# Two decoder layers on eight cores: first expert products and two value projections as single f32 products

## The chip, the cores and the metric

The kernel runs on all 8 NeuronCores of one Trainium2 chip. The batch of 32 sequences is cut into eight parts of 4 sequences, and every core runs the same program on its own part, without talking to the others. The metric is device time in microseconds (us) of the slowest core.

## The reference

Two decoder layers, each of three blocks with a residual sum and a layer norm behind each block. The model width D is 128 and a sequence has S = 128 tokens. What matters here is the two value projections and the expert blocks:

```python
# layer 0: rotary attention, windowed cross attention, experts (one of 8, gelu)
for e in range(n_experts):                     # 8 experts, F = 512
    h = jax.nn.gelu(t @ w1[e] + b1[e])         # first product
    y = h @ w2[e] + b2[e]                      # second product
    out = jnp.where(routes == e, y, out)
# layer 1: attention over levels, cross attention with box features, experts (two of 8, relu)
qkv = x @ w_qkv.T                              # its value third: first value projection
v = (values @ Wv.T + bv)                       # cross attention: second value projection
h = jax.nn.relu(jnp.einsum('td,edh->eth', xf, w1) + b1[:, None, :])
y = jnp.einsum('eth,ehd->etd', h, w2) + b2[:, None, :]
```

Every expert is computed for every token; the gates then weigh the results. All inputs and weights are f32.

## The kernel before, in words

**Staging.** A core holds its 512 tokens in SBUF as x_all (tokens on partitions) and xT_all (features on partitions). Six phases follow each other and overlap: rope, cross0, experts0 (layer 0), levels, cross1, experts1 (layer 1). A table written out by hand, SCHEDULE (line 48), gives for each of 24 slots which phase does which of its batches; each slot has four quarters, and `run` (line 2334) walks the table once for every engine. So each engine has a fixed order of instructions, and semaphores tie the engines together. Besides the six phases the table has `geometry` (box features for cross1, mostly on DVE), `split0` and `split1`, and `values0` and `values1`. All loads are issued by SP in one fixed order (lines 2272 to 2309).

**The expert blocks.** Tokens go in tiles of 256 (TB, two sequences). One quarter is one expert on one tile, called a step here: 2 tiles by 8 experts are 16 steps in each layer, 32 in all. In a step PE does `hidden` (line 1458), the first product: four chunks of 128 hidden units, each 128 x 256 in PSUM. ACT then applies bias and gelu or relu (line 1536). PE does `values` (line 1475), the second product, for the step before, in eight products of 128 x 128 (line 1483). DVE adds the gated bias (line 1615) and the gated result (line 1627).

**The splits.** A first product is three f32r products (lines 1470 to 1472): high weights by high x, high weights by low x, low weights by high x. The high part is an ACT copy into an f32r tile; the low part is the difference. For the weights, ACT makes the high part (line 1410) and POOL the low part (line 1418), 128 x 1024 at a time, four times in a layer. For x, ACT makes the high part (`high`, line 1509) and DVE the low part (`low`, line 1546), 128 x 256, once for each tile; `low` stands ahead of the gate's steps (`choose`) in DVE's order. PE waits for both low parts ahead of `hidden`.

**The value projections.** In levels and in cross1 they are made in the same way by `three_products` (line 178; its three products are lines 181 to 183), two products of 128 x 512 for each of 4 sequences. Their weights are split by `value_weights` (ACT line 165, POOL line 172), the context by lines 1270 (ACT) and 1301 (POOL), the levels' x by lines 1989 (ACT) and 2067 (DVE). The value projection of cross0 is already a single f32 product (line 944).

**Loads.** First-product weights come in pairs of experts, 512 KB each, into a ring of two places; from the third pair on, SP waits until POOL has read an old pair (line 1386).

Of the kernel before, what the change touches and what calls it, by code (L numbers as in the profile page):

```python
# [7 lines left out]
F32 = mybir.dt.float32  # L8
BF16 = mybir.dt.bfloat16
F32R = mybir.dt.float32r  # L10
# [8 lines left out]
S = 128  # L19
# [44 lines left out]
    (("levels", 3), ("values1", 0), ("cross1", -1)),  # L64
    (("cross1", 0), ("levels", 4), ("split1", 0)),
    (("cross1", 1), ("split1", 1)),
    (("cross1", 2), ("split1", 2)),
    (("cross1", 3), ("experts1", -1), ("split1", 3)),
# [7 lines left out]
class Core:  # L76


    def __init__(self, nc, stack, dram):
# [21 lines left out]
        self.att_w = [self.sb(f"att_w{n}", [128, H * 64]) for n in "qk"]  # L101
        with ExitStack() as first:


            self.att_w.append(self.sb("att_wv", [128, H * 64], stack=first))
            self.late_mem = self.sb("late_mem", [128, 4 * H * 64], stack=first)

        self.wv_low = [self.sb("wv_low0", [128, H * 64], F32R)]  # L110
        self.sb("late_wqk_place", [128, 2 * H * 64])
        self.wv_low.append(self.sb("wv_low1", [128, H * 64], F32R))
        self.sb("late_wo_place", [128, H * 64])
        self.wv_high = self.sb("wv_high", [128, H * 64], F32R)
# [14 lines left out]
        self.s_wv = [self.sem("wv_loaded0"), self.sem("wv_loaded1")]  # L129
        self.s_wvh = self.sem("wv_high_ready")  # L130
        self.s_wvl = self.sem("wv_low_ready")
# [19 lines left out]


def value_weights(core, layer, old_read=()):

    raw = (core.att_w[2][:, :], core.late_w[2])[layer]

    def scalar(act):
        def quarter(k, g):  # L160
            if g == 2 * (1 - layer):
                act.wait_ge(core.s_wv[layer], 16)
                for read in old_read:
                    act.wait_ge(*read)
                act.activation(core.wv_high[:, :], raw, ACT.Copy).then_inc(core.s_wvh, 1)
        return quarter

    def gpsimd(pool):
        def quarter(k, g):
            if g == 2 * (1 - layer):  # L170
                pool.wait_ge(core.s_wvh, layer + 1)
                pool.tensor_tensor(core.wv_low[layer][:, :], raw, core.wv_high[:, :].bitcast(F32), ALU.subtract)\
                    .then_inc(core.s_wvl, 1)
        return quarter
    return Phase(scalar=scalar, gpsimd=gpsimd)


def three_products(pe, out, left, right):

    (lh, ll), (rh, rl) = left, right  # L180
    pe.matmul(out, lh, rh, start=True, stop=False)
    pe.matmul(out, ll, rh, start=False, stop=False)
    return pe.matmul(out, lh, rl, start=False, stop=True)
# [622 lines left out]
def cross_phase(core, st, layer, x_before, xT_before, router, emb=None, scratch=None, rest_free=None):  # L806
# [20 lines left out]
    w_loaded = (core.late_loaded, 48) if boxes else (core.att_loaded, 64)  # L827
# [21 lines left out]
    if boxes:  # L849
# [12 lines left out]
        c_parts = [sb(f"cT_{part}", [128, NB * S], F32R) for part in ("high", "low")]  # L862
        s_ch, s_cl = sem("c_high_ready"), sem("c_low_ready")
# [31 lines left out]
    def load_weights(sp):  # L895
        if boxes:
            sp.dma_start(wv, dram[w + "_wv"]).then_inc(core.s_wv[1], 16)
        for t, n in zip((wq, wk) if boxes else (wq, wk, wv), "qkv"):
            sp.dma_start(t, dram[f"{w}_w{n}"]).then_inc(w_loaded[0], 16)
        sp.dma_start(wo, dram[w + "_wo"].rearrange("(c p) n -> p c n", p=128)).then_inc(w_loaded[0], 16)  # L900
# [12 lines left out]
    def tensor(pe):  # L913
# [9 lines left out]
        def project(b, part, banks):  # L923
# [5 lines left out]
            for k in banks:  # L929
# [281 lines left out]
    def scalar(act):  # L1211
# [51 lines left out]
        def quarter(k, g):  # L1263
            b = B0 + k
            now, last, older = 0 <= k < NB, 0 <= k - 1 < NB, k >= 2
            if k <= -2:
                if (k, g) == (-3, 2):

                    act.wait_ge(*rest_free)
                    act.activation(c_parts[0][:, :], core.cT_all[:, :], ACT.Copy).then_inc(s_ch, 1)  # L1270
                return
# [25 lines left out]
    def gpsimd(pool):  # L1297
        def quarter(k, g):
            if (k, g) == (-3, 3):
                pool.wait_ge(s_ch, 1)  # L1300
                pool.tensor_tensor(c_parts[1][:, :], core.cT_all[:, :], c_parts[0][:, :].bitcast(F32), ALU.subtract)\
                    .then_inc(s_cl, 1)
            if g == 0 and k >= 2:
                tail.rsqrt(pool, B0 + k - 2)
        return quarter
# [7 lines left out]
class Experts:  # L1313
# [6 lines left out]
    def __init__(self, core):  # L1320
# [3 lines left out]
        self.w1 = sb("experts_w1", [128, 2, 2 * F])  # L1324
        self.w1h = sb("experts_w1_high", [128, E // 2, 2 * F], F32R)
        self.w1l = sb("experts_w1_low", [128, E // 2, 2 * F], F32R)
# [5 lines left out]
        self.xh = sb("experts_x_high", [128, 2, TB], F32R)  # L1332
        self.xl = sb("experts_x_low", [128, 2, TB], F32R)
# [18 lines left out]
        self.s_w1h = sem("w1_high_ready")  # L1352
        self.s_w1l = sem("w1_low_ready")
        self.s_xh = sem("x_high_ready")
        self.s_xl = sem("x_low_ready")
# [26 lines left out]
    def load_w1(self, sp, layer, pair):  # L1382
        n = E // 2 * layer + pair
        if n >= 2:

            sp.wait_ge(self.s_w1l, n - 1)
        sp.dma_start(self.w1[:, n % 2, :].rearrange("p (e f) -> p e f", e=2),
                     self.core.dram[f"f{layer}_w1"][2 * pair:2 * pair + 2].rearrange("e p f -> p e f"))\
            .then_inc(self.s_w1[n % 2], 16)
# [9 lines left out]

    def split(self, layer):  # L1400

        def scalar(act):
            def quarter(k, g):
                n = E // 2 * layer + k
                if g == 1:
                    act.wait_ge(self.s_w1[n % 2], 16 * (n // 2 + 1))
                    if layer > 0:

                        act.wait_ge(self.s_h, 2 * E * HALVES * layer)
                    act.activation(self.w1h[:, k, :], self.w1[:, n % 2, :], ACT.Copy).then_inc(self.s_w1h, 1)  # L1410
            return quarter

        def gpsimd(pool):
            def quarter(k, g):
                n = E // 2 * layer + k
                if g == 2:
                    pool.wait_ge(self.s_w1h, n + 1)
# [1022 lines left out]
```

## Time and profile before

| | us |
|---|---|
| three runs, median | 409.92 |
| lowest and highest of them | 406.09, 438.71 |
| profiled execution, its own time | 406.3 |
| its span, slowest core (3) | 404.5 |
| spans of the eight cores | 398.4 to 404.5 |
| busy on that core: PE | 356.9 (88%) |
| DVE | 287.7 (71%) |
| ACT | 215.3 (53%) |
| POOL | 64.8 (16%) |

The profile is one execution of the program; its rows are those of core 3. A busy PE is not PE at its peak, since the ends of pipelined matmuls are modelled; starts are better to count with than durations. One f32 product leaves two records, one f32r product leaves one. Times of a row count from the first instruction of the span; the rest of the execution's own time (1.8 us) lies around the span.

### The profile page before, as it was taken

Reading aid. Unit: us, or ns where it says so; the run is one execution under the profiler, and the core shown is the slowest. Engines: PE = TensorE matmul, PEld = TensorE weight load, DVE = VectorE, ACT = ScalarE, POOL = GpSimd, SP = SyncE. Lnnn points to the kernel's source line nnn. Section 1 sums busy time; section 2 is a strip of 40 time slices with the busy share of each in tenths; the row PEclk is TensorE's granted clock in tenths of the full one; section 3 lists DMA queues with packets and bytes.
Section 4 is the critical chain, followed back from the end, with each engine's and each line's share of the span. In section 5 each row is a group of like instructions: output and inputs, shape, how many; then the busy total and the mean of one; then the engine's idle time right before and its main releaser. Section 6 shows DMA issues by size and latency. Waiting matters only on the chain.

```text
span 404.5 us, 9322 instructions; the slowest of 8 cores (398.4 to 404.5 us)
## 1 busy us (share of the span) xinstructions
PE 356.9 (88%) x3627; PEld 311.3 (77%) x3627; DVE 287.7 (71%) x751; ACT 215.3 (53%) x573; POOL 64.8 (16%) x106
## 2 busy tenths in 40 slices
PE   6799988887779797999799898899998977999994
PEld 3356676675569796999799898788888867999994
DVE  3679657879557788977769989637677788435634
ACT  1577465675767275647714245345465564634541
POOL 0000210122004230312104042203020231000000
PEclk9999998999889999999859798879999999999999
DMA  7891000012700140000476000002940000000000
GB/s 191 275 228 29 2 0 2 0 54 64 177 2 1 27 132 1 2 2 4 175 245 157 3 2 3 1 2 59 242 103 15 2 3 0 2 2 2 14 2 13
DMA packets 20795, 22.62 MB, mean 56 GB/s; under 512 B 3216, under 2 KB 15760, under 8 KB 20752
## 3 DMA queue, kind: packets, MB, share of 16 engines
q1 hardware_dynamic: 20752, 22.03, 20.3%
q8 instruction: 29, 0.48, 0.5%
q14 instruction: 14, 0.11, 0.1%
HBM read 19.66 MB, written 2.36 MB: 54 GB/s over the span
## 4 chain that ended last, share of the span: by engine, by line
PE 60%; DVE 27%; ACT 6%; issue 5%; DMA 1%; POOL 0%; SPq 0%; POOLq 0%; DVEq 0%; ACTq 0%
PE bank L1483 12%; PE bank L936 5%; PE bank L981 4%; PE bank L960 3%; PE bank L1470 3%; ACT probs_mem L1251 3%; PE bank L1867 3%; PE bank L1471 3%; PE bank L1848 3%; PE bank L1472 3%; PE bank L1006 3%; PE bank L1017 2%; PE bank L991 2%; PE bank L570 2%; DVE levels_probsT L2097 2%
## 5 line engine op out<-in xcount | busy, mean ns | idle before, releaser
L1536 ACT ACTIVATE experts_hidden<-bank,experts_b 128x256 f32<-128x256 f32 x128 | 50.2, 476 | 30.3 <-PE bank L1472 29.8
L1483 PE MATMUL bank<-experts_w,experts_hidden 128*128 128x128 f32 x512 | 62.4, 276 | 1.7 <-DVE experts_acc L1627 1.5
L1483 PEld LDWEIGHTS bank<-experts_w,experts_hidden 128*128 128x128 f32 x512 | 59.5, 191 | 2.3 <-ACT experts_hidden L1536 2.2
L1627 DVE SCALAR_TENSOR_TENSOR experts_acc<-bank,experts_gates,experts_acc 128x128 f32<-128x128 f32 x64 | 19.5, 347 | 33.8 <-PE bank L1483 32.5
L1470 PE MATMUL bank<-experts_x_high,experts_w_high 128*128 128x256 f32 x128 | 38.4, 300 | 4.5 <-DVE experts_x_low L1546 2.6
L1237 ACT ACTIVATE ctx_mem<-bank 128x512 f32<-128x512 f32 x32 | 19.3, 604 | 34.9 <-PE bank L991 34.9
L1471 PE MATMUL bank<-experts_x_low,experts_w_high 128*128 128x256 f32 x128 | 35.7, 279 | 0.0
L1472 PE MATMUL bank<-experts_x_high,experts_w_low 128*128 128x256 f32 x128 | 35.7, 279 | 0.0
L1470 PEld LDWEIGHTS bank<-experts_x_high,experts_w_high 128*128 128x128 f32 x128 | 24.1, 188 | 6.1 <-issue 5.9
L1117 DVE TENSOR_REDUCE cross_top<-bank 128x4 f32<-128x512 f32 x32 | 20.5, 682 | 7.5 <-PE bank L960 7.4
L1249 ACT ACTIVATE probs_mem<-bank,cross_top 128x128 f32<-128x128 f32 x64 | 18.5, 392 | 13.1 <-DVE cross_top L1117 13.1
L1251 ACT ACTIVATE probs_mem<-bank,cross_top 128x128 f32<-128x128 f32 x64 | 22.8, 383 | 4.6 <-DVE cross_top L1117 4.6
L1418 POOL TENSOR_TENSOR experts_w_low<-experts_w,experts_w_high 128x1024 fp32r<-128x1024 f32 x8 | 19.2, 2408 | 37.4 <-ACT experts_w_high L1410 37.4
L1471 PEld LDWEIGHTS bank<-experts_x_low,experts_w_high 128*128 128x128 f32 x128 | 24.1, 189 | 0.0
L1472 PEld LDWEIGHTS bank<-experts_x_high,experts_w_low 128*128 128x128 f32 x128 | 24.1, 188 | 0.0
L1615 DVE SCALAR_TENSOR_TENSOR experts_acc<-experts_b,experts_gates,experts_acc 128x128 f32<-128x128 f32 x56 | 23.0, 452 | 0.6
L991 PE MATMUL bank<-ident,probs_mem 128*128 128x128 f32 x128 | 21.0, 289 | 2.3 <-ACT ctx_mem L1237 1.3
L1129 DVE TENSOR_TENSOR probs_mem<-probs_mem,cross_inv 128x512 f32<-128x512 f32 x32 | 22.2, 693 | 1.1
L960 PE MATMUL bank<-kT_mem,qT_mem 64*128 64x128 f32 x256 | 20.8, 306 | 2.1 <-ACT probs_mem L1251 2.1
L1867 PE MATMUL bank<-val_mem,levels_probsT 128*128 128x68 f32 x128 | 18.4, 303 | 4.1 <-DVE ctx_mem L2123 2.1
L960 PEld LDWEIGHTS bank<-kT_mem,qT_mem 64*128 64x128 f32 x256 | 17.5, 206 | 5.5 <-issue 4.9
L1867 PEld LDWEIGHTS bank<-val_mem,levels_probsT 128*128 128x128 f32 x128 | 17.8, 219 | 5.0 <-issue 4.7
(257 smaller groups left out, 811.3 us busy)
## 6 DMA issues: line engine op xcount, KB each, us to landing
experts_w<-in_f_w SPq DMA_DIRECT2D x8, 512.0 KB, 6.8
experts_w<-in_f_w SPq DMA_DIRECT2D x16, 256.0 KB, 6.3
box_features<-late_mem SPq DMA_DIRECT2D x2, 1024.0 KB, 4.8
cross_feats<-box_features SPq DMA_DIRECT2D x16, 128.0 KB, 4.8
experts_b<-in_f_b SPq DMA_DIRECT2D x2, 512.0 KB, 8.3
att_wq<-in_x_wq SPq DMA_DIRECT2D x1, 512.0 KB, 9.0
att_wk<-in_x_wk SPq DMA_DIRECT2D x1, 512.0 KB, 9.8
att_wv<-in_x_wv SPq DMA_DIRECT2D x1, 512.0 KB, 10.5
```

The lines of the kernel that those rows point to most:

```text
L960: mm = pe.matmul(bank_s[odd][:, i * S:(i + 1) * S], qT[r:r + HD, par, c, :], kT[r:r + HD, par, c, :], start=True, stop=True)
L991: mm = pe.transpose(bank_p[:, i * S:(i + 1) * S], probs[:, g, i, :], core.ident[:, :])
L1117: v.tensor_reduce(top[:, g % 2, :], bank_s[g % 2][:, :].rearrange("p (h n) -> p h n", h=HG), AX.X, ALU.max, negate=True).then_inc(s_top, 1)
L1129: v.tensor_tensor(probs[:, g, :, :], probs[:, g, :, :], inv[:, g, :].rearrange("p (h a) -> p h a", a=1) .broadcast_to([128, HG, S]), ALU.m ...
L1251: ins = act.activation(probs[:, g, i, :], at, ACT.Exp, bias=minus_top, accum_out=sums[:, g, i:i + 1])
L1470: pe.matmul(hidden_chunk(c), wh, xh, start=True, stop=False)
L1471: pe.matmul(hidden_chunk(c), wh, xl, start=False, stop=False)
L1472: mm = pe.matmul(hidden_chunk(c), wl, xh, start=False, stop=True)
L1483: mm = pe.matmul(y_half(i)[:, t * D:(t + 1) * D], self.hid[:, i % 2, c, t * S:(t + 1) * S], self.w2[:, e, c, :], start=(c == 0), stop=(c = ...
L1536: act.activation(self.hid[:, i % 2, c, :], hidden_chunk(c), func, bias=self.b1[:, layer, e, c:c + 1]).then_inc(self.s_a, 1)
L1615: ins = v.scalar_tensor_tensor(out=at, in0=self.b2[:, e * D:(e + 1) * D], scalar=self.gates[:, tile % 2, t, e:e + 1], in1=from_, op0=ALU.m ...
L1867: mm = pe.matmul(bank_o[g % 2][:, i * VW:(i + 1) * VW], probsT[:, X, h // 2, :], val[:, b % 2, h, :], start=True, stop=True)
```

## The change

The high and low parts are gone, and so are the two phases that made them. The first products of the experts and the value projections of levels and cross1 read x and the weights as loaded, as one f32 product in the place of three f32r products. The first-product weights of both layers now have places of their own (all pairs of both layers), so SP no longer waits ahead of their loads, and PE waits for all four pairs of a layer at its first step. The three attention weights of levels and of cross1 load in the order q, k, v and are waited for together.

```diff
 SCHEDULE
-    (("rope", 5), ("cross0", 1), ("geometry", 5), ("split0", 0)),
-    (("rope", 6), ("cross0", 2), ("geometry", 6), ("split0", 1)),
+    (("rope", 5), ("cross0", 1), ("geometry", 5)),
+    (("rope", 6), ("cross0", 2), ("geometry", 6)),
...
 value_weights, three_products, Experts.split: removed
...
 cross_phase
-    w_loaded = (core.late_loaded, 48) if boxes else (core.att_loaded, 64)
+    w_loaded = (core.late_loaded, 64) if boxes else (core.att_loaded, 64)
...
-                elif boxes:
-                    pe.wait_ge(s_cl, 1)
-                    pe.wait_ge(core.s_wvl, 2)
-                    mm = three_products(pe, bank_j(b, k)[:, :], [t[:, c0:c0 + S] for t in c_parts],
-                                        [t[:, k * 512:(k + 1) * 512] for t in (core.wv_high, core.wv_low[1])])
                 else:
                     mm = pe.matmul(bank_j(b, k)[:, :], core.cT_all[:, c0:c0 + S], wv[:, k * 512:(k + 1) * 512],
                                    start=True, stop=True)
...
 Experts.load_w1
-        n = E // 2 * layer + pair
-        if n >= 2:
-
-            sp.wait_ge(self.s_w1l, n - 1)
-        sp.dma_start(self.w1[:, n % 2, :].rearrange("p (e f) -> p e f", e=2),
+        sp.dma_start(self.w1[:, layer, 2 * pair:2 * pair + 2, :],
...
 Experts.layer, tensor
             def hidden(tile, e, i):
-                pe.wait_ge(self.s_w1l, E // 2 * layer + e // 2 + 1)
                 if e == 0:
-                    pe.wait_ge(self.s_xl, tile + 1)
-                xh, xl = self.xh[:, tile % 2, :], self.xl[:, tile % 2, :]
+                    pe.wait_ge(tail.x_moved, tail_batches + HB * (tile % HALVES + 1))
...
                     for c in (2 * half, 2 * half + 1):
-                        cs = slice((e % 2) * F + c * 128, (e % 2) * F + (c + 1) * 128)
-                        wh, wl = self.w1h[:, e // 2, cs], self.w1l[:, e // 2, cs]
-                        pe.matmul(hidden_chunk(c), wh, xh, start=True, stop=False)
-                        pe.matmul(hidden_chunk(c), wh, xl, start=False, stop=False)
-                        mm = pe.matmul(hidden_chunk(c), wl, xh, start=False, stop=True)
+                        mm = pe.matmul(hidden_chunk(c), self.w1[:, layer, e, c * 128:(c + 1) * 128],
+                                       tokens(core.xT_all, tile), start=True, stop=True)
...
                 if first:
                     pe.wait_ge(self.s_small, 16 * 3)
+                    pe.wait_ge(self.s_w1[layer], 16 * E // 2)
...
 Experts.layer, scalar and vector: high() and low() and their calls removed
...
 levels_phase
-                    pe.wait_ge(s_xl, b + 1)
-                    pe.wait_ge(core.s_wvl, 1)
-                    mm = three_products(pe, bank_j[k][:, :], [t[:, :] for t in x_parts],
-                                        [t[:, k * 512:(k + 1) * 512] for t in (core.wv_high, core.wv_low[0])])
+                    mm = pe.matmul(bank_j[k][:, :], xT_in[:, par, :], wv[:, k * 512:(k + 1) * 512],
+                                   start=True, stop=True)
...
-                    pe.wait_ge(core.lev_loaded, 48)
+                    pe.wait_ge(core.lev_loaded, 64)
```

## Rows read from the trace of the kernel before

**Rows 1.** The page, chain that ended last: share of the span by engine.

```profile
PE 60%; DVE 27%; ACT 6%; issue 5%; DMA 1%; POOL 0%; SPq 0%; POOLq 0%; DVEq 0%; ACTq 0%
```

**Rows 2.** Windows: stretch, length, busy PE, PEld, DVE, ACT, POOL, PEclk, DMA, GB/s.

```profile
199.00:262.00 63.00, 58.60 (x994) 54.59 (x994) 52.58 (x146) 23.14 (x51) 16.07 (x31) 0.80 0.29 86
339.00:405.00 66.00, 57.42 (x510) 56.36 (x510) 32.81 (x134) 28.35 (x73) 3.27 (x8) 0.99 0.02 5
```

**Rows 3.** Chain in order of time, one late step: start, us on the chain, what.

```profile
379.51 1.78 PE bank L1483 x16
381.30 0.12 PE bank L1470
...
382.70 1.34 PE bank L1483 x12
```

**Rows 4.** Timeline of PE, products 512 wide: start, us, line, tiles, shapes, records.

```profile
96.06 1.88 PE L944 MATMUL bank<-att_wv,cT_all 128*128 128x512 f32 x4
97.78 0.28 PE L456 MATMUL bank<-cross_router_w,xT_all 128*128 128x8 f32 x2
...
173.27 0.39 PE L181 MATMUL bank<-wv_high,levels_xT_in_high 128*128 128x512 f32 x1
...
173.97 0.28 PE L1470 MATMUL bank<-experts_x_high,experts_w_high 128*128 128x256 f32 x1
```

**Rows 5.** Instructions of four split lines: count, ns min/median/max, first and last start.

```profile
L1410 ACT ACTIVATE experts_w_high<-experts_w x8: 1045/1071/1132, 74.8 to 330.2; 128x1024 fp32r<-128x1024 f32 x8
L1418 POOL TENSOR_TENSOR experts_w_low<-experts_w,experts_w_high x8: 2346/2378/2637, 80.0 to 331.4; 128x1024 fp32r<-128x1024 f32 x8
L1509 ACT ACTIVATE experts_x_high<-xT_all x4: 408/433/471, 117.7 to 367.0; 128x256 fp32r<-128x256 f32 x4
L1546 DVE TENSOR_TENSOR experts_x_low<-xT_all,experts_x_high x4: 414/417/424, 118.2 to 368.6; 128x256 fp32r<-128x256 f32 x4
```

**Rows 6.** Instructions of four DVE lines, columns as in the group before.

```profile
L304 DVE TENSOR_SCALAR late_mem<-late_mem x2: 675/1466/2256, 76.3 to 93.6; 64x1024 int32<-64x1024 int32 x2
L319 DVE TENSOR_SCALAR late_mem<-late_mem x2: 683/1604/2525, 136.2 to 148.8; 128x1024 f32<-128x1024 f32 x2
L1615 DVE SCALAR_TENSOR_TENSOR experts_acc<-experts_b,experts_gates,experts_acc x56: 318/347/2468, 127.4 to 398.2; 128x128 f32<-128x128 f32 x56
L2105 DVE COPY levels_probsT<-levels_fineT x8: 218/220/1791, 190.3 to 255.9; 32x128 f32<-32x128 f32 x8
```

**Rows 7.** Timeline of POOL, two splits in a row, with the idle before.

```profile
127.34 4.76 POOL L1418 TENSOR_TENSOR experts_w_low<-experts_w,experts_w_high 128x1024 fp32r<-128x1024 f32 x2 [5.05 <-ACT experts_w_high L1410]
```

**Rows 8.** Timeline of PE, pieces with an idle time before them (in brackets).

```profile
99.99 2.02 PE L1017 MATMUL bank<-att_wo,ctxT_mem 128*128 128x128 f32 x16 [1.44 <-DVE logits_all L462]
...
118.80 0.36 PE L1470 MATMUL bank<-experts_x_high,experts_w_high 128*128 128x256 f32 x1 [1.70 <-DVE experts_x_low L1546]
...
133.11 2.02 PE L1483 MATMUL bank<-experts_w,experts_hidden 128*128 128x128 f32 x16 [1.50 <-DVE experts_acc L1627]
...
136.39 2.02 PE L1017 MATMUL bank<-att_wo,ctxT_mem 128*128 128x128 f32 x16 [1.14 <-DVE logits_all L462]
...
152.57 0.36 PE L1470 MATMUL bank<-experts_x_high,experts_w_high 128*128 128x256 f32 x1 [0.91 <-issue]
...
161.12 0.30 PE L1794 MATMUL bank<-ident,x_all 128*128 128x128 f32 x1 [1.02 <-DVE x_all L1643]
...
198.68 1.24 PE L1867 MATMUL bank<-val_mem,levels_probsT 128*128 128x68 f32 x8 [1.98 <-issue]
...
342.40 1.09 PE L1006 MATMUL bank<-ctx_mem,val_mem 128*64 128x128 f32 x16 [1.54 <-DVE probs_mem L1106]
```

**Rows 9.** Waits of SP's queue: who for whom, us in total, times, longest.

```profile
SPq L1387 <- POOL experts_w_low L1418: 138.8, 4, 64.3
```

**Rows 10.** Cores: span and mean granted clock, the slowest and the fastest.

```profile
core 3: 404.5 us, clock 0.949
...
core 4: 398.4 us, clock 0.965
```

More of the change, by code:

```diff
@@ L9 @@
 BF16 = mybir.dt.bfloat16
-F32R = mybir.dt.float32r
 I32 = mybir.dt.int32
@@ L63 @@
     (("levels", 2),),
[L64 to L68, printed above, removed]
+    (("levels", 3), ("cross1", -1)),
+    (("cross1", 0), ("levels", 4)),
+    (("cross1", 1),),
+    (("cross1", 2),),
+    (("cross1", 3), ("experts1", -1)),
     (("experts1", 0), ("cross1", 4)),
@@ L99, in __init__ @@
         self.att_wo = self.sb("att_wo", [128, H * 64 // 128, D])
[L101 to L114, printed above, removed]
+        self.att_w = [self.sb(f"att_w{n}", [128, H * 64]) for n in "qkv"]
+        self.late_mem = self.sb("late_mem", [128, 4 * H * 64])
         self.late_w = [self.late_mem[:, i * H * 64:(i + 1) * H * 64] for i in range(3)]
@@ L150, in take_banks @@
         return self.freed, rank
[L153 to L183, printed above, removed]
 def claim(engine, before, *banks):
@@ L803, in rope_phase, with cross_phase @@
     return phase
-def cross_phase(core, st, layer, x_before, xT_before, router, emb=None, scratch=None, rest_free=None):
+def cross_phase(core, st, layer, x_before, xT_before, router, emb=None, scratch=None):
     dram = core.dram
@@ L895, in load_weights @@
     def load_weights(sp):
[L896 to L898 removed]
+        for t, n in zip((wq, wk, wv), "qkv"):
             sp.dma_start(t, dram[f"{w}_w{n}"]).then_inc(w_loaded[0], 16)
@@ L1398, in load_w2 @@
                 .then_inc(self.s_w2, 16)
[L1400 to L1417, printed above, removed]
-                    pool.tensor_tensor(self.w1l[:, k, :], self.w1[:, n % 2, :], self.w1h[:, k, :].bitcast(F32),
-                                       ALU.subtract).then_inc(self.s_w1l, 1)
-            return quarter
-        return Phase(scalar=scalar, gpsimd=gpsimd)
     def layer(self, layer, tail, tail_batches):
@@ L1505, in scalar @@
         def scalar(act):
-            def high(tile):
-                act.wait_ge(tail.x_moved, tail_batches + HB * (tile % HALVES + 1))
-                act.activation(self.xh[:, tile % 2, :], tokens(core.xT_all, tile), ACT.Copy).then_inc(self.s_xh, 1)
             def exponentials(tile):
@@ L1522, in quarter @@
                         act.wait_ge(self.s_small, 16 * 3)
-                        high(tile + 1)
                         exponentials(tile + 1)
@@ L1531, in quarter @@
                         act.preload_act_table(func)
-                elif e == E - 1 and i % STEPS < STEPS - 1:
-                    high(tile + 1)
                 for c in range(FC):
@@ L1543, in vector @@
         def vector(v):
-            def low(tile):
-                v.wait_ge(self.s_xh, tile + 1)
-                v.tensor_tensor(self.xl[:, tile % 2, :], tokens(core.xT_all, tile),
-                                self.xh[:, tile % 2, :].bitcast(F32), ALU.subtract).then_inc(self.s_xl, 1)
             def choose(tile, part):
@@ L1653, in quarter @@
                         v.wait_ge(self.s_small, 16 * 3)
-                        low(tile + 1)
                         choose(tile + 1, 0)
@@ L1658, in quarter @@
                     choose(tile, 1)
-                if e == E - 1 and not last:
-                    low(tile + 1)
                 if not first:
@@ L1714, in levels_phase @@
     ctx, ctxT = core.ctx_mem, core.ctxT_mem
-    wq, wk = core.att_w[0:2]
+    wq, wk, wv = core.att_w
     wo = core.att_wo
@@ L1722, in levels_phase @@
     xT_in = sb("xT_in", [128, 2, S])
-    x_parts = [sb(f"xT_in_{part}", [128, S], F32R) for part in ("high", "low")]
     top = sb("top", [128, 2, 16])
@@ L1774, in load_weights @@
             sp.wait_ge(*read)
-        sp.dma_start(core.att_w[2][:, :], dram["a1_wv"]).then_inc(core.s_wv[0], 16)
-        for t, n in zip(core.att_w, "qk"):
+        for t, n in zip(core.att_w, "qkv"):
             sp.dma_start(t[:, :], dram[f"a1_w{n}"]).then_inc(core.lev_loaded, 16)
@@ L1981, in move_in @@
             act.activation(xT_in[:, b % 2, :], bank_x[:, (b % 2) * S:(b % 2 + 1) * S], ACT.Copy).then_inc(s_xe, 1)
-        def high(b):
-            act.wait_ge(s_xe, b + 1)
-            if b > 0:
-                for k in range(2):
-                    act.wait_ge(s_prj[k], FILLS * b)
-            act.activation(x_parts[0][:, :], xT_in[:, b % 2, :], ACT.Copy).then_inc(s_xh, 1)
         def exponentials(b, X):
```

44 lines of the change are left out of this document (5 added, 39 removed), and 2 rows, old and new, of the table SCHEDULE.

## The prediction

> **What bounds the kernel now.** I read the chain of waits first. PE carries 60% of it and DVE 27%, ACT and POOL next to nothing [rows 1]. So work taken off ACT and POOL counts only where PE or DVE waits for it, and work added on PE counts at once where PE is the bound. The windows then separate two kinds of stage. From 339 to the end PE has 57.4 us of work in 66 and DVE half of that: PE bounds it. From 199 to 262 PE and DVE are both nearly full, and the clock granted to PE is 0.80 of 2.4 GHz, so part of that stretch runs at 1.2 GHz [rows 2]. Third, the idle times of PE, each with what ended it, show where it waits for others: most of them end with DVE [rows 8].
>
> **The price of a first product.** In a late step PE never waits. The second product begins at 379.51 and takes 1.78 us for 16 records; the first product runs from 381.30 to 382.70, which is 1.40 us for 12 f32r records of 256 columns; the period is 3.19 us [rows 3]. So an f32 record of 128 columns costs 1.78/16 = 0.111 us. The trace holds no f32 record of 256 columns, but two neighbours: 128 columns at 0.111, and 512 columns at (97.78 - 96.06)/4 = 0.430 us, in cross0's value projection [rows 4]. In a straight line between them 256 columns cost 0.111 + 0.319/3 = 0.217 us. The bounds are half of the wide one, 0.215, and twice the narrow one, 0.222. Four chunks are eight records: 1.74 us, against 1.40. Each step gains **0.33 us of PE work** (0.31 to 0.37), and 32 steps 10.6 us.
>
> The Trainium skill (FP8 and Floating Point Precision, TensorE Precision Notes) has a rule that speaks against the change more strongly: a true f32 product is four passes through the array, high and low parts all crossed, where the split needs three. Taken alone it makes the first product 1.40 x 4/3 = 1.87 us, 0.47 more in each step. By the rule the last stage below would be 2.1 us longer and the time 411.2. The rows disagree a little, since an f32r record of 256 columns takes 0.117 us and not half of an f32 one; I go by them.
>
> **The price of a value projection.** Three f32r products 512 wide take 173.97 - 173.27 = 0.70 us; two f32 records take 0.86 [rows 4]. That is 0.16 more for each of 2 x 4 x 2 = 16, or 2.6 us. PE is given 13.2 us in all.
>
> **What is taken away.** ACT loses 8 copies of 1.07 us and 4 of 0.43, POOL 8 subtractions of about 2.4, DVE 4 of 0.42 [rows 5], and the like for the value projections. ACT and POOL time as such is worth nothing, by the chain. But POOL's subtractions have a second price. While two of them run, from 127.34 to 132.10 [rows 7], DVE's L1615 takes 2.4 us twice, against a median of 0.35. L304 takes 2.26 against 0.68, L319 2.53 against 0.68 and L2105 1.79 against 0.22 [rows 6], each beside one of POOL's splits, with an end just behind POOL's. These delays, 4.1 + 1.6 + 1.8 + 1.6 us, go with the splits.
>
> **The sum, stage by stage** (span of 404.5 us; shifts of PE's order against now).
>
> To 118. L304's delay sits in front of the logits that L1017 waits for, 1.44 us at 99.99 [rows 8]. I take 1.2, since the transposes ahead of L1017 end a little before: **-1.2** (0 to -1.4). The two weight copies of ACT in this stage cost nothing: ACT waits for PE or DVE behind each. Without that cover they would cost 1.07 each.
>
> 118 to 161. Five waits of PE stand here, 1.70 + 1.50 + 1.14 + 0.91 + 1.02 = 6.3 us [rows 8], and ten first products bring 3.3. The 1.70 is the wait for x's low part. Without it the next in line is ACT's last exponentials of cross0, which hold PE's banks until just before `high` starts at 117.7 [rows 5]; so PE starts at 117.8, 1.0 earlier. The 1.50 is the wait for L1627, behind L1615's 4.1 of delay: it goes whole. The 0.91 is the second tile's low part, behind L319's delay: it goes whole as well. The other two stay in part, since what follows them is paced by ACT (a table load and the first gelu of the tile) and DVE (the norm before 161.12), and these chains start earlier by DVE's delays and by `low`, which stood ahead of `choose`. Followed from step to step this gives **-2.2** at 161.12. The bounds: no wait shrinks, +3.3; all of them vanish, -3.0.
>
> 161 to 199. Six first products and three value products add 2.0 + 0.5. Now PE waits 1.98 us before 198.68, behind DVE's transposes and last sums [rows 8]; these absorb what PE is late, up to 2.0. DVE's own start depends on PE's scores in part. I take **+1.0** (0 to +2.5).
>
> 199 to 262. Five value products add 0.8; two of them stand ahead of a wait for DVE and are hidden, three are not (+0.5). The low parts of the levels' x leave DVE (-0.2). The delay of L2105, 1.6, lies ahead of the last batch's context, but PE reaches that product only 0.7 earlier. **-0.4** (-1.8 to +0.8).
>
> 262 to 339. Six value products, each ahead of a copy that DVE waits for: **+1.0** (0 to +1.0). The four weight splits here delay no DVE instruction, as L304, L319, L1615 and L2105 are none of this stage, and ACT's copies lie in its waits; if they did not, 0.2 to 0.4 more would come back.
>
> 339 to 342. PE waits 1.54 at 342.40 for L1106, and L1106 stands behind `low` on DVE [rows 8]: **-0.4** (-1.5 to +0.3), and the first product of the first tile hides in what is left of the wait.
>
> 342 to the end. 15 first products, with PE bound throughout and no cover [rows 2]: **+5.0** (4.7 to 5.6).
>
> Sum: -1.2 - 2.2 + 1.0 - 0.4 + 1.0 - 0.4 + 5.0 = +2.8. The span goes from 404.5 to 407.3. The profiled execution took 406.3, 1.8 more than its span: **409.1 us**. The median of the three runs shown is 409.92 and their lowest 406.09, so the profiled one lies near the low end, and the sum keeps to it. The ends of the bounds give 13.5 more and 3.0 less: 419.8 and 403.3.
>
> **Queues.** SP waited 138.8 us in four places for POOL's splits [rows 9], and the loads behind them in its order are layer 1's: box features and second-product weights. Those have waits of their own (PE's box products, the end of layer 0's experts), which end no earlier, so they land no earlier; the weight pairs land long before use. The new wait for all four pairs comes with a wait for second-product weights already there; layer 1's last pair is issued right behind these, at a price of under one transfer, which idle DMA queues before 339 hide. If that cover were gone, the first step of layer 1 would be late by one transfer. The later value weights of cross1 are in one group with the others and land in the same burst.
>
> **Rivals.**
>
> *PE bounds every step (slower).* Place: both expert blocks. If PE's order is what decides at 133, 152 and 198 too, and DVE's freed time only turns into DVE waiting, then the 13.2 us stay, less the 1.0 and 0.4 of waits that name the low parts: +11.8, 418.1 us. For it: PE's share of the chain. Against it: four of five idle times before 161.12 end with DVE [rows 8]. It decides from 8.1 us (2%, about what a measurement of this kernel can tell from no change), that is if less than 5.1 of the 13.2 is paid back. Chance 0.20, of it 0.18 beyond 2%.
>
> *The clock moves.* Cores with the same program differ by 6.1 us, with mean clocks of 0.949 and 0.965 [rows 10]; the lower level is granted in the thin stretches, 199 to 262 above all [rows 2]. Shifted by some us, and with longer products there, the slowest core may get as little of it as core 4 has: 409.1 - 6.1 = 403.0 us; or as much more the other way, 415. Nothing in the rows says which. Chance 0.17, of it 0.02 faster by more than 2%.
>
> *Width is free (faster).* If records of 256 columns ran at the pace of the f32r ones, 0.117, bound by the load of weights that each record has, the first product would take 0.94 and a step lose 0.47; the last stage would give -7 instead of +5, and the time would be about 397. Against it: 512 columns cost 0.430, in proportion to the width [rows 4]. Chance 0.05, faster by 2%. It is also the case in which the change would not do to PE what I say it does.
>
> *The forecast.* PE pays in the last stage, DVE's relief pays back before it: 409.1, by itself 405 to 413. Chance 0.58.
>
> **How the numbers follow.** The time is the forecast's, 409 rounded. The range 403 to 418 takes in the clock's side and most of the first rival and leaves out "width is free" (0.05), the top of the first rival (about 0.08) and the clock's extremes (about 0.04). Beyond 2% faster: 0.05 + 0.02 = 0.07. Slower: 0.18. Within 2%: 0.75.
>
> **What the profile after would show.** Eight records for a first product and a period of 3.5 us in the late steps; 3.2 or less would prove the price wrong, 3.65 the page's rule right. No L1615 near 2.4 us and no L304 over 0.7. PE's wait at 133 gone, its first product at about 116.6 in the span's own time; PE's wait before the first product of levels' context (now 1.98) shorter; box features landing as before. The prediction is wrong if the late steps stay at 3.2, if the experts of layer 0 end later than 198.7, or if the lower clock covers more or less of 199 to 262 than now.

## The result and the profile after

| | before | after |
|---|---|---|
| median time, 20 executions each | 405.44 us | 409.02 us |
| ratio, 95% interval | | 1.0088, 1.0069 to 1.0107 |
| profiled execution, and its span | 406.3, 404.5 us | 408.11, 406.3 us |
| mean span of a core, over the executions that the ratios use (before: those of the first set of experiments) | 400.4 us | 403.7 us |
| mean granted clock of the same | 0.9596 | 0.9595 |
| PE, DVE, ACT, POOL busy | 356.9, 287.7, 215.3, 64.8 us | 364.6, 274.7, 206.4, 39.1 us |

The changed kernel is 0.9% slower: 13 us of DVE, 9 of ACT and 26 of POOL are gone, PE has 7.7 us more, and the median is 3.6 us higher. (The 7.7 is no test of the forecast's 13.2 us of PE work: busy time contains modelled ends and depends on the clock, so prices are read from starts.) Ratios leave out executions in which the chip held some cores at the lower clock for long; in the second set of experiments below these were most, so of that set no time is used, and three of its kernels were timed again.

The page's chain that ended last, by engine. In [rows 1] PE had 60% and DVE 27%.

```profile
PE 68%; DVE 18%; ACT 7%; issue 4%; DMA 1%; POOL 0%; SPq 0%; POOLq 0%; DVEq 0%; ACTq 0%
```

The chain in order of time, late steps of layer 1 (start, us on the chain, what), against [rows 3]:

```profile
377.96 1.73 PE bank L1365 x8
379.69 1.78 PE bank L1377 x16
381.47 1.73 PE bank L1365 x8
```

A first product is eight records in 1.73 us, 0.216 each, where the three f32r products took 1.40; the second product is unchanged at 1.78. The period is 381.47 - 377.96 = 3.51 us against 3.19.

The timeline of PE, with the idle time before a piece in brackets, against [rows 8]. The two rows without brackets answer to the waits at 133.11 and 152.57 there:

```profile
114.89 1.97 PE L1365 MATMUL bank<-xT_all,experts_w 128*128 128x256 f32 x8 [1.08 <-ACT probs_mem L1193]
...
128.82 1.95 PE L1377 MATMUL bank<-experts_w,experts_hidden 128*128 128x128 f32 x16
...
131.63 2.02 PE L959 MATMUL bank<-att_wo,ctxT_mem 128*128 128x128 f32 x16 [0.74 <-DVE logits_all L413]
...
151.43 1.99 PE L1365 MATMUL bank<-xT_all,experts_w 128*128 128x256 f32 x8
...
156.24 0.30 PE L1669 MATMUL bank<-ident,x_all 128*128 128x128 f32 x1 [1.02 <-DVE x_all L1525]
...
194.97 1.80 PE L1740 MATMUL bank<-val_mem,levels_probsT 128*128 128x68 f32 x8 [1.98 <-issue]
...
339.67 1.09 PE L948 MATMUL bank<-ctx_mem,val_mem 128*64 128x128 f32 x16 [2.00 <-DVE probs_mem L1048]
```

The 1.50 at 133 and the 0.91 at 152 are gone. The wait of 1.70 before layer 0's first product is 1.08 now and ends with ACT's exponentials, where it ended with x's low part. The 1.02 before levels and the 1.98 before levels' context are as they were; the one at 339.67 has grown from 1.54 to 2.00. Instructions of four DVE lines (count, ns min/median/max, first and last start), which answer to [rows 6]:

```profile
L255 DVE TENSOR_SCALAR late_mem<-late_mem x2: 673/674/675, 74.9 to 92.2; 64x1024 int32<-64x1024 int32 x2
...
L270 DVE TENSOR_SCALAR late_mem<-late_mem x2: 681/682/683, 131.4 to 144.9; 128x1024 f32<-128x1024 f32 x2
...
L1497 DVE SCALAR_TENSOR_TENSOR experts_acc<-experts_b,experts_gates,experts_acc x56: 319/347/1411, 124.2 to 400.0; 128x128 f32<-128x128 f32 x56
...
L1962 DVE COPY levels_probsT<-levels_fineT x8: 218/222/225, 186.2 to 251.5; 32x128 f32<-32x128 f32 x8
```

The long ones have fallen to the length of their fellows, but for one bias sum of 1.41 us. Windows (stretch, length, busy PE, PEld, DVE, ACT, POOL, PEclk, DMA, GB/s), against [rows 2]:

```profile
199.00:262.00 63.00, 59.24 (x930) 52.31 (x929) 48.84 (x137) 21.34 (x48) 12.54 (x28) 0.80 0.26 72
...
339.00:405.00 66.00, 60.41 (x438) 56.59 (x438) 30.10 (x120) 28.30 (x69) 3.27 (x8) 0.99 0.01 3
```

On this core the lower clock takes the same share of 199 to 262 as before (0.80 in both).

Where the time went is read best from how far a landmark has moved, that is, the start of a chosen instruction (for a step, its first gelu or relu). The table holds differences of the median start over the eight cores, one profiled execution each; L1117, L1536, L2105 and L1106 of the kernel before mark the stages. A whole column carries the start's own scatter, about 0.5 us, seen in its first row. And each kernel is here by one execution: the profiled one of the kernel before has a mean span of 401.5 us, where its executions average 400.4, so a column against it can show up to 1 us of gain too much by its end.

| us, median of cores | after - before | dead_splits - after | three_raw - after | l1_split - after | values_f32_2 - before | pieces_2 - before | pieces_vf_2 - before |
|---|---|---|---|---|---|---|---|
| cross0, 9th reduction (83.4 before) | +0.53 | -0.26 | +0.27 | -0.45 | +0.09 | +0.19 | -0.25 |
| cross0, last reduction (109.5) | -0.69 | +0.23 | +0.35 | -0.51 | -0.08 | -0.61 | -1.04 |
| layer 0, first gelu (118.4) | -2.42 | +0.75 | +1.23 | -0.47 | -0.17 | -0.61 | -1.19 |
| layer 0, fifth step (137.1) | -2.53 | +2.20 | +0.04 | -0.47 | -0.16 | -2.56 | -3.15 |
| layer 0, second tile (153.5) | -2.93 | +2.20 | -0.97 | -0.47 | -1.54 | -2.56 | -4.53 |
| levels, first copy (188.2) | -1.98 | +2.19 | -1.68 | -0.48 | -1.49 | -2.54 | -4.49 |
| cross1, first reduction (262.2) | -2.50 | +1.61 | -3.36 | -1.33 | -3.24 | -4.06 | -5.88 |
| cross1, last reduction (328.7) | -1.49 | +1.54 | -3.43 | -1.39 | -1.75 | -3.97 | -4.83 |
| layer 1, second step (341.5) | -1.82 | +1.54 | -3.34 | -1.05 | -1.75 | -3.97 | -4.83 |
| end (400.9) | +2.69 | +1.69 | -7.20 | -5.59 | -1.75 | -4.00 | -4.66 |

The first column is the change: 2.5 us are won by the start of levels (1.98 + 0.53), 1.0 is lost in cross1, and 4.5 in the last stage. In means of the cores the two profiles end 2.3 us apart, where the mean spans of all executions differ by 3.3: the gap is that one execution of the kernel before.

### The profile page after: what moved, and what is told of

It is laid out like the page before. It is cut to its first block, busy times and chain, and to the rows that moved or that the text cites. A ratio compares the mean times of both kernels' runs of the same rounds, so it can differ in the third digit from the quotient of the medians.

```text
span 406.3 us, 8944 instructions; the slowest of 8 cores (401.8 to 406.3 us)
## 1 busy us (share of the span) xinstructions
PE 364.6 (90%) x3483; PEld 308.4 (76%) x3483; DVE 274.7 (68%) x743; ACT 206.4 (51%) x554; POOL 39.1 (10%) x95
## 4 chain that ended last, share of the span: by engine, by line
PE 68%; DVE 18%; ACT 7%; issue 4%; DMA 1%; POOL 0%; SPq 0%; POOLq 0%; DVEq 0%; ACTq 0%
PE bank L1377 13%; PE bank L1365 12%; PE bank L883 6%; PE bank L1740 4%; PE bank L923 4%; PE bank L902 3%; ACT probs_mem L1193 3%; PE bank L948 3%; PE bank L886 3%; PE bank L1723 3%; PE bank L959 2%; PE bank L933 2%; PE bank L521 2%; PE bank L1760 1%; PE bank L1726 1%
## 5 line engine op out<-in xcount | busy, mean ns | idle before, releaser
L1423 ACT ACTIVATE experts_hidden<-bank,experts_b 128x256 f32<-128x256 f32 x128 | 53.1, 472 | 35.4 <-PE bank L1365 34.6
L1377 PEld LDWEIGHTS bank<-experts_w,experts_hidden 128*128 128x128 f32 x512 | 61.7, 192 | 2.0 <-ACT experts_hidden L1423 0.4
L1365 PE MATMUL bank<-xT_all,experts_w 128*128 128x256 f32 x256 | 61.1, 382 | 1.1 <-ACT probs_mem L1193 1.1
L1365 PEld LDWEIGHTS bank<-xT_all,experts_w 128*128 128x128 f32 x256 | 46.3, 190 | 7.7 <-issue 2.1
L933 PEld LDWEIGHTS bank<-ident,probs_mem 128*128 128x128 f32 x128 | 14.3, 141 | 7.8 <-issue 5.4
L948 PE MATMUL bank<-ctx_mem,val_mem 128*64 128x128 f32 x256 | 18.3, 287 | 2.0 <-DVE probs_mem L1048 2.0
L521 PE MATMUL bank<-rope_kT,rope_qT 128*128 128x512 f32 x32 | 16.8, 607 | 3.3 <-DVE rope_shifted L645 1.0
L1497 DVE SCALAR_TENSOR_TENSOR experts_acc<-experts_b,experts_gates,experts_acc 128x128 f32<-128x128 f32 x56 | 19.2, 383 | 0.6
L948 PEld LDWEIGHTS bank<-ctx_mem,val_mem 128*64 128x64 f32 x256 | 14.4, 142 | 4.6 <-DVE probs_mem L1048 2.4
L923 PEld LDWEIGHTS bank<-cross_wbox,cross_feats 128*128 128x128 f32 x128 | 16.8, 191 | 1.1 <-issue 0.5
## 6 DMA issues: line engine op xcount, KB each, us to landing
att_wk<-in_x_wk SPq DMA_DIRECT2D x1, 512.0 KB, 10.2
```

Source lines behind the costliest of these rows:

```text
L521: pe.matmul(bank_s[i % 2][:, :], qT[:, par, i, :], kT[:, par, :, :].rearrange("p g n -> p (g n)"), start=True, stop=True).then_inc(s_score ...
L923: mm = pe.matmul(out[:, :, 16 * j:16 * j + 16], feats[:, par, 4 * X + j, :], wbox[:, h0:h0 + 8, :], start=False, stop=(j == 3), skip_group ...
L933: mm = pe.transpose(bank_p[:, i * S:(i + 1) * S], probs[:, g, i, :], core.ident[:, :])
L948: mm = pe.matmul(bank_o[HD * odd:HD * odd + HD, cc * S:(cc + 1) * S], val[:, b % 2, h, :], probsT[:, h, :], start=True, stop=True)
L1365: mm = pe.matmul(hidden_chunk(c), self.w1[:, layer, e, c * 128:(c + 1) * 128], tokens(core.xT_all, tile), start=True, stop=True)
L1377: mm = pe.matmul(y_half(i)[:, t * D:(t + 1) * D], self.hid[:, i % 2, c, t * S:(t + 1) * S], self.w2[:, e, c, :], start=(c == 0), stop=(c = ...
```

## The experiments

**Which half of the price is real.** l1_split is the changed kernel with layer 1 (`top2`) split again:

```
+                        if top2:
+                            wh, wl = [t[:, e, c * 128:(c + 1) * 128] for t in (self.w1h, self.w1l)]
+                            pe.matmul(hidden_chunk(c), wh, xh, start=True, stop=False)
+                            pe.matmul(hidden_chunk(c), wh, xl, start=False, stop=False)
+                            mm = pe.matmul(hidden_chunk(c), wl, xh, start=False, stop=True)
+                            continue
                         mm = pe.matmul(hidden_chunk(c), self.w1[:, layer, e, c * 128:(c + 1) * 128],
                                        tokens(core.xT_all, tile), start=True, stop=True)
```

> The changed kernel with layer 1's first products, and only they, split again as in the kernel before (weights' copies and subtractions during cross1, x's before the tiles). Theory (PE pays in the last stage, DVE's relief pays back ahead of it): the late period falls from 3.51 us to 3.19, the last stage gives back its 4.5 us, and the splits in cross1 cost 0 to 0.4: about 404.7 us, 0.998 of the kernel before (405.4). Rival (each of the 16 products costs its 0.33 us in full and nothing else counts): 409.0 - 5.3 = 403.7. Rival (the four subtractions of POOL in cross1 delay DVE as those of layer 0 do, some 2 us): 406.5 to 407.

Measured: 405.16 us, 1.0015 of the kernel before (0.9983 to 1.0047). Two late steps of its chain:

```profile
367.98 1.78 PE bank L1420 x16
369.76 0.12 PE bank L1404
...
371.16 1.78 PE bank L1420 x16
```

The period is 371.16 - 367.98 = 3.18 us again, and between layer 1's second step and the end 4.5 us come back (-5.59 + 1.05). From cross1's first to its last reduction, while POOL subtracts, nothing is lost (-1.33 to -1.39), as the forecast had it for this stage. The rival of 2 us there falls. Without the single products of layer 1 the slowdown is gone. But what the rest of the change wins is less than the column says. It has 1.5 us net ahead of layer 1 (2.5 less 1.0), which would make this ratio 0.9963, outside its interval; the mean spans give 0.7 (399.7 against 400.4).

The opposite half, l0_split, has layer 0 split in the same way, layer 1 single, and two loads moved:

```
-                experts.load_w1(sp, 1, 0)
-                experts.load_w1(sp, 1, 1)
...
                 experts.load_b2(sp, 1)
+                sp.wait_ge(experts.s_h, 2 * E * HALVES)
+                experts.load_w1(sp, 1, 0)
+                experts.load_w1(sp, 1, 1)
```

> The opposite half: layer 0's first products split again, layer 1's single f32 (its first two weight pairs are loaded behind the end of layer 0's products, since their place holds layer 0's high parts). Theory: layer 0 gets back the delays of the kernel before, about 2 us at the first experts' step and at the start of levels, and layer 1 keeps its 4.5 us: 409.9 to 411.5 us, above both kernels. Rival (PE bounds every step): layer 0's 16 products give back 5.3 us: 403.7.

Measured: 411.48 us, 1.0158 (1.0110 to 1.0205). The time is as expected; the place is not. Against the changed kernel the first gelu is 1.44 us later, but layer 0's cheaper products win that back: levels starts 0.30 earlier. Then 2.7 us are lost up to cross1 (2.43 later at its first reduction), where hardly anything of the splits is left. The lower clock doesn't explain it: between these two landmarks the traces' clock rows give 22.1 us a core at 1.2 GHz (mean of the eight), in the changed kernel 22.0. Whether the moved loads did it was not tried. The rival (403.7) falls.

**What paid back in layer 0.** dead_splits is the changed kernel with layer 0's four weight splits done for nobody:

```
+    act.activation(self.w1h[:, k % 2, :], raw(k), ACT.Copy).then_inc(self.s_w1h, 1)
+    pool.tensor_tensor(self.w1h[:, k % 2, :], raw(k), self.w1h[:, k % 2, :].bitcast(F32),
+                       ALU.subtract).then_inc(self.s_w1l, 1)
```

> The changed kernel, with layer 0's weight splits (4 copies on ACT, 4 subtractions on POOL) done where the kernel before does them, and read by nobody: PE's work and waits are those of the changed kernel. Theory (POOL's subtractions hold DVE up): the bias sums that took 2.4 us and the 2.26 us subtraction come back, the experts of layer 0 start 1.2 us later and their wait at 133 us is open again; 1.5 to 3.5 us more at the start of levels, 410.5 to 412.5 in all. Rival (what paid back was the wait for x's low part, or ACT's time): within 0.5 us of 409.0, though the long DVE operations are seen.

Measured: 410.72 us, 1.0153 of the kernel before (1.0097 to 1.0208), 1.7 more than the changed kernel. Its timelines of DVE and POOL, core 6:

```profile
91.04 2.27 DVE L256 TENSOR_SCALAR late_mem<-late_mem 64x1024 int32<-64x1024 int32 x1
```

```profile
123.96 4.78 DVE L1530 SCALAR_TENSOR_TENSOR experts_acc<-experts_b,experts_gates,experts_acc 128x128 f32<-128x128 f32 x2
```

```profile
123.86 4.73 POOL L1346 TENSOR_TENSOR experts_w_high<-experts_w,experts_w_high 128x1024 fp32r<-128x1024 f32 x2 [6.83 <-ACT experts_w_high L1339]
```

Two bias sums stand still for as long as POOL's two subtractions last, and PE then waits for DVE again, where the changed kernel has no wait (128.82 above):

```profile
129.59 2.02 PE L1406 MATMUL bank<-experts_w,experts_hidden 128*128 128x128 f32 x16 [0.82 <-DVE experts_acc L1542]
```

In the table 2.2 us are gone by the fifth step, and 1.5 to 2.2 stay gone. The time alone would not settle it, since the lower end of its interval is near the changed kernel's ratio. PE's products are those of the changed kernel; what came back is POOL's work and ACT's four copies. ACT's part can be told apart by the steps' first gelus, against the changed kernel's: steps one to five are later by 0.75, 0.75, 2.27, 0.75 and 2.20 us. The third stands behind two of the copies (1.99 us from 122.73 on), and one step later their delay is made up. The fifth, behind PE's wait for the sums, stays late.

dead_pieces cuts each of these subtractions into four:

```
-                    pool.tensor_tensor(self.w1h[:, k % 2, :], raw(k), self.w1h[:, k % 2, :].bitcast(F32),
-                                       ALU.subtract).then_inc(self.s_w1l, 1)
+                    for p in range(4):
+                        ps = slice(p * F // 2, (p + 1) * F // 2)
+                        op = pool.tensor_tensor(self.w1h[:, k % 2, ps], raw(k)[:, ps],
+                                                self.w1h[:, k % 2, ps].bitcast(F32), ALU.subtract)
+                    op.then_inc(self.s_w1l, 1)
```

> The changed kernel with layer 0's weight splits done and read by nobody, as in the run before, but each of POOL's four subtractions of 1024 columns cut into four of 256. Theory (a DVE operation on SBUF stands still until the POOL instruction that is running ends): the 4.78 us for two bias sums and the 2.27 us subtraction shrink to some 1.5 and 1.3 us, and of the 1.7 us that the whole splits cost 1.0 to 1.5 come back: about 409.4. Rival (POOL keeps its hold from one instruction to the next): 410.7 again, with the long DVE operations as they were.

Its time is not used. Its timelines of DVE and POOL, core 1:

```profile
127.31 1.52 DVE L1533 SCALAR_TENSOR_TENSOR experts_acc<-experts_b,experts_gates,experts_acc 128x128 f32<-128x128 f32 x2
```

```profile
127.22 2.89 POOL L1348 TENSOR_TENSOR experts_w_high<-experts_w,experts_w_high 128x256 fp32r<-128x256 f32 x4 [7.12 <-ACT experts_w_high L1339]
```

4.78 us have become 1.52, while POOL needs 2.89 for what took it 2.35 (no piece takes under 0.72). Each sum now stands still for one piece, 0.8 us, and no longer for a whole subtraction, 2.4. The operation that took 2.27 takes 0.68 here (the one behind it 1.10):

```profile
93.77 0.68 DVE L256 TENSOR_SCALAR late_mem<-late_mem 64x1024 int32<-64x1024 int32 x1
```

From cross0's 9th reduction to the fifth step 1.2 of the 2.5 us come back in the medians, and all of it between the fourth and the fifth step: the third step's gelu is as late behind ACT's copies as in the run before, so ACT is not the cause of that loss. The 1.0 us that the dead splits cost up to the first gelu does not come back here, though the long operation ahead of it is gone; the runs leave open why. The Trainium skill (SBUF — State Buffer, Who interferes with whom) says that DVE and GpSimd share a pair of ports as an exclusive lock that its holder keeps for a whole instruction, and that a DVE instruction with two SBUF inputs contends for it. The rows of the two sums, which read two tiles, agree (2.4 us beside a subtraction of 2.35, 0.8 beside a piece of 0.72).

**PE's records without any splits.** three_raw:

```
+    for n in range(3):
+        mm = pe.matmul(hidden_chunk(c), self.same[:, 0:128], self.same[:, 128:128 + TB],
+                       start=n == 0, stop=n == 2)
```

> The changed kernel, with each first product three f32r products again, all of one constant 128x128 block of weights and a constant x, both rounded once ahead of the experts: PE's records are those of the kernel before, with no splits anywhere. The computation is changed: the experts' first products don't use their x and weights, so the time is that of the work alone. Theory: the last stage gives 4.5 to 5 us back, and of layer 0's 5.3 us 1 to 3 (the waits for DVE and ACT open again): 401 to 403.5 us. Rival (PE bounds every step): all 10.6 us come back, 398.4.

Measured: 400.60 us, 0.9882 (0.9838 to 0.9926), 0.4 below the expected stretch. Of the 10.6 us of PE work 8.4 come back, give or take 2, so the time alone hardly parts it from the rival; the places do. The table has 3.9 in the last stage, but up to levels only 2.0 of layer 0's 5.3, and 1.7 from there to cross1, though the two kernels differ little there. Its window, with the granted clock third from the end:

```profile
199.00:262.00 63.00, 59.04 (x959) 51.18 (x959) 50.02 (x140) 24.65 (x62) 12.62 (x28) 0.89 0.29 71
```

This core was granted 0.89 where the changed kernel's had 0.80. From levels' first copy to cross1's first reduction the clock rows give three_raw 16 us a core at 1.2 GHz, the changed kernel 22, and within three_raw the cores with less of it are faster (10.2 us: 68.6 and 70.1 us for the stretch; 23.6 us: 74.4). So the 1.7 goes with the clock; why less of the lower clock was given is not shown.

**Towards a faster kernel.** The next three start from the kernel before. pieces cuts POOL's eight weight subtractions in four as above; values_f32 takes over only the hunks of the change on the value projections and their splits; pieces_vf does both. The edit of pieces:

```
-                    pool.tensor_tensor(self.w1l[:, k, :], self.w1[:, n % 2, :], self.w1h[:, k, :].bitcast(F32),
-                                       ALU.subtract).then_inc(self.s_w1l, 1)
+                    for p in range(4):
+                        ps = slice(p * F // 2, (p + 1) * F // 2)
+                        op = pool.tensor_tensor(self.w1l[:, k, ps], self.w1[:, n % 2, ps],
+                                                self.w1h[:, k, ps].bitcast(F32), ALU.subtract)
+                    op.then_inc(self.s_w1l, 1)
```

> The kernel before, all of its products as they were, with POOL's eight weight subtractions cut into four of 256 columns each. Theory: DVE's 2.4 us bias sums and the 2.26 us operation shrink, the wait of 1.5 us at 133 closes in large part, 1.0 to 2.5 us less than before: 403 to 404.2. Rival (the hold is kept, or PE takes the gain back): 405.2.

> The kernel before with only the value projections of levels and cross1 as single f32 products, and without their splits; the experts are split as before. By the terms of the forecast: 0.74 to 1.0 us more in cross1, where the changed kernel's trace shows 0.74; about 0.4 less in levels; up to 0.9 less at the second tile of layer 0, where the delay of a 0.68 us operation to 2.53 us goes: 404.5 to 405.7, no difference to before. Rival (their price of 2.6 us is paid in full): 407.8.

> Both together: the value projections as single f32 products, the experts split with POOL's subtractions in quarters. Theory: the gains add, 402.5 to 404 us, below both kernels (0.993 to 0.997 of the kernel before). Rival (the stage from 199 to 262 takes it back by the lower clock): 405.

By the medians of their cores levels started 2.2, 2.1 and 4.1 us earlier than in the kernel before. Timed again:

> The quarters alone, once more for their time: levels starts 2.2 us earlier in its traces and nothing else differs: 403 us (0.9945) if 199 to 262 keeps its length; 405 if not.

> The single f32 value projections alone, once more for their time: levels starts 2.1 us earlier in its traces, cross1 costs 0.7 us more: 403.8 us (0.9965) if 199 to 262 keeps its length, 405 (no difference) if the lower clock takes the gain back.

> The kernel of the run before with value projections as single f32 products and POOL's weight subtractions in quarters, once more for its time: in its traces levels starts 4.1 us earlier than in the kernel before on the undisturbed cores, cross1 costs 0.7 us more, and the last stage is the kernel before's. If the stage from 199 to 262 keeps its length: 3.4 us less, 401.8 us, 0.9915 of the kernel before. If the lower clock takes half of it back: 403.5, 0.996. If it takes all: 405.2.

| | median | ratio to before | 95% interval |
|---|---|---|---|
| pieces_2 | 401.82 us | 0.9907 | 0.9871 to 0.9943 |
| values_f32_2 | 402.74 us | 0.9940 | 0.9905 to 0.9974 |
| pieces_vf_2 | 400.89 us | 0.9881 | 0.9841 to 0.9921 |

All three are below both kernels, and each a little below what was expected. The two gains come at different places: the pieces' between first gelu and fifth step (-0.61 to -2.56), the values' from there to the second tile (-0.16 to -1.54), and both columns' in pieces_vf_2. The price of the single value projections in cross1 is 1.49 there (-3.24 to -1.75) and 1.05 in pieces_vf_2; expected was 0.7 to 1.0. In pieces_2 the bias sums are short, though every product is split as before; the row answers to L1615 in [rows 6]:

```profile
L1618 DVE SCALAR_TENSOR_TENSOR experts_acc<-experts_b,experts_gates,experts_acc x56: 318/347/1419, 126.2 to 394.8; 128x128 f32<-128x128 f32 x56
```

One wait is left as it was, in pieces_vf_2's timeline of PE:

```profile
115.68 0.36 PE L1408 MATMUL bank<-experts_x_high,experts_w_high 128*128 128x256 f32 x1 [1.69 <-DVE experts_x_low L1484]
```

## Why the prediction was right or wrong

The forecast was 409.1 us and the median is 409.02, in the range, and within 2% of before (0.75). But it named no direction against the kernel before, and there it failed. The step is the base that the sum was set on, the sentence "The median of the three runs shown is 409.92 and their lowest 406.09, so the profiled one lies near the low end, and the sum keeps to it". Over 20 executions the kernel before has a median of 405.44, from 402.80 up: the profiled 406.3 lay 0.9 above the median and not near the low end, and only one of the 20 exceeded 409.92. Read against 409.92 the forecast is a gain of 0.2%; what the working gave was +2.8 on 406.3, a loss of 0.7%. The measured loss is 0.88% (0.69 to 1.07), 3.6 us. So the sum had the sign and most of the size, and the base beside it hid both. That 409.1 and 409.02 meet so closely is luck: the base was 0.9 too high and the sum 0.8 too low. Which stage of the sum is short by that can't be told from one profiled execution of each kernel.

**Price of a first product.** Forecast 0.217 us a record, 1.74 a product, period about 3.5; measured 0.216, 1.73 and 3.51. "Width is free" falls. The four passes of the Trainium skill (FP8 and Floating Point Precision, TensorE Precision Notes), which the prediction turned into an estimate of 1.87 and 3.65, are too much here.

**Stage by stage**, forecast against the first column, which is one execution of each kernel:

| stage | forecast | measured |
|---|---|---|
| to the start of levels, in all | -1.2 - 2.2 + 1.0 = -2.4 | -2.5 |
| 199 to 262 | -0.4 | -0.5 |
| 262 to 339 | +1.0 | +1.0 |
| 339 to 342 | -0.4 | -0.3 |
| 342 to the end | +5.0 | +4.5 |

The sum up to levels is right, its parts less so. *To 118*: the delay of L304 gave the forecast 1.2 (+0.53 to -0.69). Behind it the forecast let PE start 1.0 earlier. Counted from cross0's last reduction, layer 0's first product starts 6.0 us on in place of 7.2 (medians of the cores), 1.2 earlier, and its wait ends with ACT's exponentials, which the forecast had named as next in line. But the first gelu gains 1.7, more than PE: its path runs through ACT, which the forecast followed here only as the holder of PE's banks. ACT's rows, first before, then after:

```profile
118.97 0.22 ACT L1516 ACTIVATE experts_t_b<-experts_t_c 128x16 f32<-128x16 f32 x1 [0.85 <-DVE experts_t_c L1584]
...
120.50 1.57 ACT L1536 ACTIVATE experts_hidden<-bank,experts_b 128x256 f32<-128x256 f32 x4
```

```profile
114.35 0.28 ACT L1406 ACTIVATE experts_t_b<-experts_t_c 128x16 f32<-128x16 f32 x1
...
116.03 1.70 ACT L1423 ACTIVATE experts_hidden<-bank,experts_b 128x256 f32<-128x256 f32 x4
```

`high` (0.43) and the wait of 0.85 for DVE, which had `low` in front, are gone. That x's split is what held this gelu is seen in pieces_vf_2, where it is kept and the first gelu has hardly moved against cross0's last reduction (-1.04 to -1.19). *118 to 161*: the waits at 133 and 152 went whole, as forecast, and by the second tile had more than paid for the dearer products (-2.42 to -2.93). dead_splits shows the cause: with POOL's subtractions back, PE waits for the sums again, and between the fourth and the fifth step 1.45 us are lost. *161 to 199*: the +1.0 was right (-2.93 to -1.98), its reason wrong. "These absorb what PE is late, up to 2.0" named the wait of 1.98; it is 1.98 still. The steps ahead of it gave 0.19 us each on the mean, from -0.06 to 0.55, in place of 0.33. *The last stage* came to 4.5 in place of 5.0: most steps gave 0.32 to 0.33, but two at the start of the second tile 0.16 each. l1_split shows that it is all the first products'.

**199 to 262.** The clock rival gave 403.0 or 415. The mean granted clock did not move (0.9596, 0.9595), so it falls for this change. The stage is still the least certain, since the executions of one kernel differ in how long its cores are at 1.2 GHz there. From levels' first copy to cross1's first reduction the profile of the kernel before has 25 us a core of it, that of pieces_2 20, with the same products; they pass it in 74.2 and 73.1 us (means of the cores). So a forecast of half a microsecond can't be judged from one profile there.

**PE bounds every step** falls: its 418.1 is 9 us off, and in three_raw layer 0 gives back 2.0 of 5.3 us, not all.

**Queues.** SP's waits for POOL are gone, and no computing engine waits for a transfer after the first microseconds, as forecast; no run tested the transfers' cover.

## What to carry to other kernels

Dropping a split to unload idle engines pays only where those engines hold up the bound one; where PE alone sets the pace, each dearer product is paid in full. Look for operations of one engine that last several times their median beside another engine's long instruction: there, cutting the long instruction into four won 0.9%, while removing it at the price of dearer products lost as much. And set a forecast against the time of the execution it was worked out from, as a difference with a sign; a median of three is no base.

## What the runs showed of the hardware that was not expected

A POOL subtraction of 1024 columns takes 2.35 us, and four of 256 take 2.89 in all; yet the two DVE sums beside them fall from 4.78 to 1.52 us. The hold goes the other way too: in dead_pieces a piece takes 0.72 us at the least, and 1.71 at the most, the longest beside DVE's `tensor_tensor` of 1024 columns (core 1, POOL from 131.44 to 133.15, DVE from 130.98 to 132.56).

```profile
L1348 POOL TENSOR_TENSOR experts_w_high<-experts_w,experts_w_high x16: 718/752/1712, 80.2 to 133.1; 128x256 fp32r<-128x256 f32 x16
```

A float32 record 256 wide takes 0.216 us and an f32r one 0.117, so one float32 product (two records) costs 1.24 times three f32r products, less than 4/3. And pieces_2 won 1.5 us more between the start of levels and cross1 (-2.54 to -4.06), a stage in which none of its products changed. Its cores were at 1.2 GHz for 5 us less there than in the one profile of the kernel before, so this goes with the clock of two single executions and is no merit of the pieces that the runs show.
